# One register read of a tile's expert in each step, in place of a batch of four

**Profile.** How to read it: one execution, slowest core, us unless ns; L and a number is a source line. 1 busy time by engine, 2 the same in 40 slices (tenths; PEclk the granted TensorE clock), 3 DMA queues, 4 the chain that set the end, 5 groups by cost and what they waited for, 6 DMA issues and landing times.

```text
span 297.2 us, 8046 instructions
## 1 busy us (share of the span) xinstructions
PE 246.1 (83%) x2203; PEld 209.4 (70%) x2203; DVE 188.4 (63%) x711; ACT 157.8 (53%) x437; POOL 167.6 (56%) x201
## 2 busy tenths in 40 slices
PE   0669885969999999995887778787949999999970
PEld 0466475959999999954634445656949999999850
DVE  3986696855866666506788789664626766666416
ACT  1226592634666665562597982343625666666520
POOL 7547777774565555524834667347775455555610
PEclk9999998998999999999799999999979999999996
DMA  7858954445611111145001212342145511111156
GB/s 228 249 163 248 318 113 125 122 113 132 151 51 38 38 38 39 35 113 200 1 2 36 71 36 72 96 126 77 56 111 142 145 49 38 38 39 39 38 198 243
DMA packets 30577, 30.94 MB, mean 104 GB/s; under 512 B 5060, under 2 KB 23912, under 8 KB 30536
## 3 DMA queue, kind: packets, MB, share of 16 engines
q1 hardware_dynamic: 24928, 20.89, 24.6%
q0 software_dynamic: 4544, 9.38, 9.7%
q10 hardware_dynamic: 1064, 0.16, 0.3%
HBM read 15.90 MB, written 12.42 MB: 95 GB/s over the span
## 4 chain that ended last, share of the span: by engine, by line
PE 44%; POOL 24%; issue 12%; DMA 9%; DVE 6%; ACT 4%; SPq 0%; POOLq 0%; DVEq 0%; ACTq 0%
PE ps L1189 22%; POOL sorted L466 18%; PE ps L1080 6%; PE ps L1082 5%; PE ps L1081 5%; DMA w1raw<-routed 4%; PE ps L1169 3%; POOL rstd L436 2%; DMA sorted<-rows,slot 2%; ACT y L594 2%; DMA routed<-y,xg 1%; DVE bn L718 1%; POOL routed L474 1%; DMA xg<-sorted 1%; ACT rows L530 1%
## 5 line engine op out<-in xcount | busy, mean ns | idle before, releaser
L577 ACT ACTIVATE h<-ps,b1T 128x128 f32<-128x128 f32 x312 | 89.3, 367 | 71.6 <-PE ps L1082 62.0
L474 POOL DMA_INDIRECT routed<-y,xg x78 | 74.7, 957 | 59.6 <-DVE y L922 52.3
L1189 PE MATMUL ps<-w,h 128*128 x624 | 88.9, 288 | 0.0
L466 POOL DMA_INDIRECT sorted<-rows,slot x64 | 65.1, 1018 | 32.6 <-issue 18.4
L1189 PEld LDWEIGHTS ps<-w,h 128*128 128x128 f32 x624 | 77.2, 195 | 0.6
L1082 PE MATMUL ps<-xgT,w 128*128 128x128 f16 x312 | 62.0, 226 | 0.0
L1080 PE MATMUL ps<-xgT,w 128*128 128x128 f16 x312 | 61.8, 226 | 0.1
L1081 PE MATMUL ps<-xgT,w 128*128 128x128 f16 x312 | 61.3, 224 | 0.0
L912 DVE CAST xgT<-ps 128x128 f16<-128x128 f32 x78 | 22.7, 291 | 37.8 <-PE ps L1082 29.4
L1151 PEld LDWEIGHTS ps<-w,h_sh 128*128 128x128 f32 x256 | 31.4, 196 | 7.6 <-ACT h_sh L551 6.3
L922 DVE SCALAR_TENSOR_TENSOR y<-ps,xg,y 128x128 f32<-128x128 f32 x78 | 27.4, 351 | 14.2 <-PE ps L1189 10.1
(11 more groups left out here) (157 smaller groups left out, 293.8 us busy)
## 6 DMA issues: line engine op xcount, KB each, us to landing
xg<-sorted SPq DMA_DIRECT2D x78, 65.0 KB
w1raw<-routed SPq DMA_DIRECT2D x8, 512.0 KB, 6.0
w1raw<-in_L_ffn_Wfc SPq DMA_DIRECT2D x1, 2048.0 KB, 9.3
rows<-rows SPq DMA_DIRECT2D x8, 256.0 KB, 2.8
routed<-y,xg POOLq DMA_INDIRECT x78, 2.2
sorted<-pads SPq DMA_DIRECT2D x16, 65.0 KB
xs<-in_L_attn_x SPq DMA_DIRECT2D x4, 256.0 KB, 3.8
sorted<-rows,slot POOLq DMA_INDIRECT x64, 3.9
```

The costliest lines, as they stand in the source:

```text
L466: pool.indirect_dma_start(out=sorted_dram[layer][:, :], out_offset=bass.IndirectOffsetOnAxis(ap=slot[:, at:at + 1], axis=0), in_=rows[:, k ...
L474: pool.indirect_dma_start(out=routed_dram[layer][:, :], out_offset=bass.IndirectOffsetOnAxis(ap=xgt_i[:, i, C:C + 1], axis=0), in_=y[:, i ...
L577: ins = act.activation(h[:, i % H_BUFS, at], bank(i % UP_BANKS)[:, at], ACT.Gelu_apprx_tanh, scale=un_reg, bias=b1T[:, ds(e * J + j, 1)])
L1189: ins = pe.matmul(to, h[:, i % H_BUFS, j * P:(j + 1) * P], w2f[:, ds(e * HID + j * C, C)], start=(j == 0), stop=(j == J - 1))
```

**Old kernel.**

| | us |
|---|---|
| median of three runs | 299.78 (298.59 to 300.0) |
| profiled execution | 298.89 |
| span of its trace | 297.2 |
| PE busy | 246.1 (83%) |
| DVE busy | 188.4 (63%) |
| ACT busy | 157.8 (53%) |
| POOL busy | 167.6 (56%) |

**Computes.**

```python
x = x + 0.5 * _ffn(_layernorm(x), ...)
x = x + _attn(_layernorm(x), ...)      # gates, scan over time, plus its input
x = x + 0.5 * _ffn(_layernorm(x), ...)

def _moe_forward(x, ...):
    shared = new_gelu(xf @ Wfc_s + bfc_s) @ Wproj_s + bproj_s
    probs = softmax(xf @ Wr); topk_p, topk_i = top_k(probs, 2)   # normalised to gate
    for e in range(8):
        h = new_gelu(xf @ Wfc[e] + bfc[e]) @ Wproj[e] + bproj[e]
        routed = routed + h * gate[:, e:e + 1]
    return shared + routed
```

**Change tried.** Before the loop each engine reads three numbers, and then one number in each step, three tiles ahead. ScalarE reads it behind the four gelus, VectorE behind the split, and TensorE between the second and the third product of `down` (in the first two steps, which have no `down`, behind `up`). In layer 0 VectorE makes the table of the late tiles one step earlier.

```diff
-REGS = 4
 REGS_AHEAD = 3
...
-        def read_experts(eng, regs, layer, i):
-
-            if i < G and (i == 0 or i >= EARLY and (i - EARLY) % REGS == 0):
-                n = EARLY if i == 0 else min(REGS, G - i)
-                eng.wait_ge(experts_known, 2 * layer + (1 if i == 0 else 2))
-                eng.load(regs[i:i + n], tile_expert[0:1, column(i):column(i) + n])
+        def read_expert(eng, regs, layer, i):
+
+            if i < G:
+                if i == EARLY:
+                    eng.wait_ge(experts_known, 2 * layer + 2)
+                eng.load(regs[i:i + 1], tile_expert[0:1, column(i):column(i) + 1])
+
+        def read_first(eng, regs, layer):
+
+            eng.wait_ge(experts_known, 2 * layer + 1)
+            eng.load(regs[0:REGS_AHEAD], tile_expert[0:1, 0:REGS_AHEAD])
...
             def routed_tiles(layer):
-                read_experts(act, regs, layer, 0)
+                read_first(act, regs, layer)
                 act.load(un_reg, un[0:1, 1:2].bitcast(I32))
                 for i in range(G):
-                    read_experts(act, regs, layer, i + REGS_AHEAD)
                     gelu(layer, i, act.snap(regs[i], min_val=0, max_val=E - 1))
+                    read_expert(act, regs, layer, i + REGS_AHEAD)
...
-                    read_experts(dve, regs, layer, i + REGS_AHEAD - 3)
+                    read_expert(dve, regs, layer, i + REGS_AHEAD)
...
-                    if layer == 0 and i == 3:
+                    if layer == 0 and i == 2:
                         late_table(0)
...
                 for j in range(J):
                     ins = pe.matmul(to, h[:, i % H_BUFS, j * P:(j + 1) * P], w2f[:, ds(e * HID + j * C, C)],
                                     start=(j == 0), stop=(j == J - 1))
+                    if j == 1:
+                        read_expert(pe, regs, layer, i + 2 + REGS_AHEAD)
                 ins.then_inc(down_ready, 1)
...
                 for i in range(G + 2):
-                    read_experts(pe, regs, layer, i + REGS_AHEAD)
                     if i + 2 < G:
                         turn(layer, i + 2)
...
                     if i >= 2:
                         down(layer, i - 2, e[i - 2])
+                    else:
+                        read_expert(pe, regs, layer, i + REGS_AHEAD)
```

More of the change, by code:

```diff
@@ L925, in routed_tiles @@
             def routed_tiles(layer):
-                read_experts(dve, regs, layer, 0)
+                read_first(dve, regs, layer)
                 split(layer, 0)
@@ L1190, in down @@
                                     start=(j == 0), stop=(j == J - 1))
+                    if j == 1:
+                        read_expert(pe, regs, layer, i + 2 + REGS_AHEAD)
                 ins.then_inc(down_ready, 1)
             def routed_tiles(layer):
-                read_experts(pe, regs, layer, 0)
+                read_first(pe, regs, layer)
                 if layer == 0:
```

**Estimate beforehand.** It took TensorE's sequencer, without slack, to bound the tile loops: 8.4 us of single reads less 2.55 us of batch reads gives 5.9 us a loop, 11.7 for both, so 311.5 us, range 307.5 to 314.5.

**Effect.** New time over old: 1.0489, so slower.

The changed kernel took 313.6 us in the median of four runs (310.78 to 315.36), the kernel before 299.5 us (298.59 to 300.0). The estimated ratio is 1.0489 with a 95% interval of 1.0435 to 1.0543 (the two medians alone give 1.047). Every ratio here is estimated from fast runs alone, while the medians are of all runs of a kernel, some of which were slower at a lower granted clock. The profiled execution took 310.78 us, its span is 309.0 us against 297.2, a difference of 11.8 us.

The account below looks back on a forecast made before the run.

Parts of the forecast that it names:

- The sequencer sets the pace, though the engine is shown busy without a gap: Tile loops: without reads TensorE's sequencer needs 1.76 us a step against 1.73 us of matmuls, so it has no slack.
- One number costs about as much to read as four: Register reads: ScalarE's read of four takes 0.312 us and of one 0.304 us; 0.30 us is taken on TensorE too.
- The read has nowhere to hide, so its place does not matter: TensorE's steps: no slack hides a read wherever in the step it stands; a step becomes about 2.06 us.
- VectorE and ScalarE have room for their reads; the earlier table brings nothing: Tile loops: a step of about 2.06 us fits both engines' reads beside their work; the earlier late table gains nothing.
- The sum, 5.9 us more a loop and 11.7 in both: Both tile loops: 8.4 us of added single reads against 2.55 us of lost batches, 5.9 us more per loop, 11.7 for both.
- The single reads: Each loop once the late tiles have come: 28 TensorE reads of one number at 0.30 us add 8.4 us.
- The batch reads that went: Each loop on TensorE: six batches of 0.333 us and the last of 0.547 go, 2.55 us saved.
- The other side: TensorE's read is short or covered by two queued fp32 products: 1.73 us steps, 295.3 us; over 0.5% faster given 0.07.

**Why the prediction was right.**

The changed kernel took 313.6 us against 299.5 us. The main cause is that TensorE's sequencer, which hands the engine its instructions in order, had no slack, and now spends 0.302 us on a read in every step: a tile's step, from transpose to transpose, went from 1.83 us in the mean (12 steps from 87.59 to 109.49 us) to 2.08 us. With TensorE's reads alone put back to batches of four the kernel took 299.82 us, beside 299.94 us of the kernel before.

1. *The sequencer sets the pace, though the engine is shown busy without a gap.* Right. The forecast put the sequencer at 1.76 us a step without reads, against 1.73 us of the matmuls. With no read in TensorE's loops the kernel took 294.79 us (the forecast for that was 295), and the sequencer 1.74 us a step, slightly less than forecast. (The forecast rested on four steps of the kernel before; its twelve steps from 85.5 to 107.4 us, less three reads of 0.333 us, give 1.74 too.) The engine still ran at 1.73 us there, since the sequencer's lead, 1.3 us a few steps behind the first late tile, was not used up at the last one (1.0 us was left). With so little between the two, a read has no slack to go into once the lead is gone.

2. *One number costs about as much to read as four.* Right: 0.302 us on TensorE, where 0.30 had been taken from a single read on ScalarE, against 0.332 us for four. The Trainium skill, "DMA: Bandwidth & Descriptors", section "Latency and other measured facts", puts the floor of a `tensor_load` at about 600 ns and says that loads are unrolled by four to spread it. By that floor, 29 reads would take an estimated 17.4 us a loop; the trace has half of that, 0.302 us a read, and the measurement decides. Taking four together agrees with the trace.

3. *The read has nowhere to hide, so its place does not matter.* Right. Between the second and third fp32 product the engine has work queued, but only work that the sequencer handed over shortly before. Now the gap is seen behind the read (1.16 us for the four products in place of 0.99) and, since the sequencer starts the next step with less of a lead, in the fp16 products (0.90 us in place of 0.78). With the read moved to the start of the step the kernel took 312.58 us, the same within the intervals. One thing does hide reads: a lead that the sequencer has gained while the engine ran slower. In the kernel before the engine was granted half its clock (0.51) for 3.4 us just behind the first late tile, and the two batch reads that followed left the steps at 1.73 us. The Trainium skill, "Perfetto Trace Analysis", section "Sequencer-only Instruction (DRAIN, etc)", says that the sequencer is ready for the next instruction only once such an instruction has executed; the traces agree, in that a step of the sequencer is 0.34 us longer with a read of 0.302 us (2.08 us against 1.74).

4. *VectorE and ScalarE have room for their reads; the earlier table brings nothing.* Right. With both of them back to batches, and TensorE alone reading in each step, the kernel took 312.97 us; with them reading in each step and TensorE in batches, 299.82 us. Their reads, of 0.304 and 0.277 us, cost nothing that shows. The transpose of the first late tile began within 0.2 us of where it had been (64.31 and 64.49 us).

5. *The sum, 5.9 us more a loop and 11.7 in both.* Slightly low. From the transpose of the first late tile to the last transpose the loops grew by 6.2 and 6.7 us, 12.9 in all, and the median by 14.1. The kernel without reads in TensorE's loops tells the terms apart. The single reads had been put at 8.4 us a loop (28 of 0.30 us) and cost 8.5 and 8.8; there were 29 of them, not 28. The batch reads that went had been put at 2.55 us, their whole length, and had cost 2.3 and 2.2, as the lead hid a part of them. That the single reads came so near 8.4 us is in part luck. Once the lead is gone a single read costs 0.34 us and not 0.30. A stretch of half clock just behind the first late tile made up for it: it lengthens the loop without reads (its first two steps there took 2.49 and 2.99 us), while the changed kernel's trace has no such stretch there in layer 0, and in layer 1 its sequencer worked ahead meanwhile, so that the next reads were hidden. With reads of two numbers in every second step (310.3 us) the loop shrank by 0.45 us more than the occupied time did, so about 0.03 us may go with each read beside its duration; what that is was not settled. The 1.2 us between the 12.9 of the loops and the 14.1 of the median is within the spread of one kernel's runs (310.78 to 315.36). The traces put such a spread into the stretch between the loops, which takes 82.6 to 84.5 us at a granted clock of 0.98 and 85.9 to 86.6 at 0.94.

The other side, that a read of one number is short or hidden behind the queued products, had been put at 295.3 us. Neither held: it took 0.302 us, and the place made no difference.

**What to carry to other kernels.**

Before spreading or moving register reads, compare two periods: that of the engine's work alone, in a stretch without them, and that of its sequencer, from the starts of its own instructions in the trace. If the sequencer's is the longer one (here 1.74 us against 1.73), every read adds at least its duration once the sequencer's lead is used up, at either of the two places tried here, and a busy share of 100% does not show it. Read numbers in groups of four: here four cost 0.33 us together, and one costs 0.30.

**What the runs showed of the hardware.**

The price of a read is not steady in its length. On TensorE one number took 0.302 us, two 0.547 us (36 reads), three 1.01 and 0.78 us (the reads before the two loops), four 0.332 us and nine 1.09 and 0.87 us (the same place in the kernel before). So a pair costs nearly as much as two single reads, and four cost hardly more than one. Where in a group of four the pair starts hardly matters: pairs that start where a read of four would took 0.547 us at 120.1 us of the trace, those that start two numbers on 0.531 at 116.2 us. A read of four from another place than the start of a group was not tried.
